# An adaLN block on one core: a prologue with its first batch split on VectorE, its third in pieces, and x loaded late

## The diff under test

VectorE splits q and k of batch 0 alone, all three parts; before, GpSimd did the first two. The loads of x for batches 4 to 6 are issued behind the stack DMAs of batch 0, those of the feed-forward weights behind batch 1's; batch 7 follows batch 2's stack, and batches 8 to 15 are loaded one for each iteration. The q and k of batch 2 are projected in pieces of 128 columns between the score matmuls of batch 0; ScalarE copies them to `RAW`, and GpSimd multiplies them by the tables, where VectorE did it before. GpSimd's memsets (`constants`) and `split_max` of batch 0 now come ahead of batch 2's turn and split. Batch 3 is normalised on GpSimd. The hardware loop is over iterations 2 to 9, SyncE's is unrolled, and `signs` is in iteration 10 in place of 9.

```diff
-FIRST_X = 4
+FIRST_X = 3
+LOOPED = (2, 10)
+FIRST_LATE = 7
...
-SIGNS, WIDE, NARROW = 9, 10, 11
+SIGNS, WIDE, NARROW = 10, 10, 11
...
-        X_CHUNKS = [0, 1, 2, 4, 8, 16]
+        X_CHUNKS = [0, 1, 2, 4, 7, 16]
...
@@ SyncE
-            load_x(3)
-            load_x(4)
-            sp.dma_start(U0[:, :, :], k0.rearrange("(s p) n -> p s n", s=2)).then_inc(ffn_loaded, 16)
-            sp.dma_start(U1[:, :, :], k1.rearrange("(s p) n -> p s n", s=BLOCKS)).then_inc(ffn_loaded, 16)
-            sp.dma_start(U2[:, :, :], k2.rearrange("(s p) n -> p s n", s=BLOCKS)).then_inc(ffn_loaded, 16)
+
+            def load_late(n):
+
+                sp.dma_start(X[:, n], x_v[:, n]).then_inc(x_late[n % RING], 16)
+
+            def load_weights():
...
+                if FIRST_LATE < 7 + b.known < BATCHES:
+                    load_late(7 + b.known)
...
-            for n in range(PROLOGUE):
-                whole_stack(Batch(0, n))
+            whole_stack(Batch(0, 0))
+            load_x(3)
+            whole_stack(Batch(0, 1))
+            load_weights()
             max_rows(Batch(0, 0))
+            whole_stack(Batch(0, 2))
+            load_late(FIRST_LATE)
             sp.wait_ge(norow_set, 1)
             iteration(Batch(0, 0))
-            with sp.Fori(0, 2) as turn:
-                for j in range(RING):
-                    iteration(Batch(turn, 1 + j))
-            for b in range(9, BATCHES):
+            for b in range(1, BATCHES):
                 iteration(Batch(0, b))
...
@@ GpSimd
+            def turn_copies(b):
+
+                pool.wait_ge(raw_copied, 2)
+                wait(pool, part1, b.known)
+                pool.tensor_tensor(TURNED[:, :, :], RAW[:, :, :], ROPE[:, :, :], ALU.mult).then_inc(turned_k, 1)
...
-            pool.wait_ge(turned_k, 1)
-            first_part(Batch(0, 0))
-            pool.wait_ge(sum_ready, 1)
-            pool.wait_ge(part1, 1)
-            second_part(Batch(0, 0))
-            deviation(Batch(0, 3))
             rotate_and_split(Batch(0, 1))
-            rotate_and_split(Batch(0, 2))
-            split_max(Batch(0, 0))
+            normalise(Batch(0, 3))
             for r in range(RING):
                 constants(r)
             pool.memset(NOROW[:, :], 0.0).then_inc(norow_set, 1)
+            split_max(Batch(0, 0))
+            turn_copies(Batch(0, 2))
+            rotate_and_split(Batch(0, 2))
             iteration(Batch(0, 0))
...
@@ ScalarE
             row_ones(2)
+            row_ones(3)
+            for n, (which, ready) in enumerate((("q", q_ready), ("k", k_ready))):
+                act.wait_ge(ready, PROLOGUE)
+                act.activation(RAW[:, n, :], START[which], ACT.Copy).then_inc(raw_copied, 1)
             copy_v(Batch(0, 2))
-            row_ones(3)
...
@@ VectorE
+            def rotate_and_split_first(b):
+
+                halves = TURNED[:, :, 0:SEQ], TURNED[:, :, SEQ:2 * SEQ]
+                parts = QKP[b.pair]
+                dve.wait_ge(turned_k, 1)
+                dve.tensor_tensor(parts[:, :, 0, :], *halves, ALU.add).then_inc(part1, 1)
+                dve.tensor_tensor(QK[:, :, :], *halves, ALU.add).then_inc(sum_ready, 1)
+                dve.wait_ge(part1, 1)
+                dve.wait_ge(sum_ready, 1)
+                dve.tensor_tensor(parts[:, :, 1, :], QK[:, :, :], parts[:, :, 0, :], ALU.subtract).then_inc(part2, 1)
+                dve.tensor_tensor(REST[:, :, :], QK[:, :, :], parts[:, :, 0, :], ALU.subtract).then_inc(rest_ready, 1)
+                dve.wait_ge(rest_ready, 1)
+                dve.wait_ge(part2, 1)
+                dve.tensor_tensor(parts[:, :, 2, :], REST[:, :, :], parts[:, :, 1, :], ALU.subtract).then_inc(part3, 1)
...
-            sum_parts(first)
-            measure(fourth)
-            normalise(third)
-            rest_part(first)
-            third_part(first)
-            dve.wait_ge(eye_loaded, 16)
-            dve.tensor_copy(EYEB[:, :], EYE[:, :]).then_inc(eyeb_set, 1)
+            rotate_and_split_first(first)
             turn_q(second)
             turn_k(second)
-            normalise(fourth)
+            normalise(third)
+            measure(fourth)
             for j in range(STEPS):
                 maxima(first, j)
-                if j == 1:
-                    turn_q(third)
-                    turn_k(third)
-                if j == 4 and DVE_AT["statistics"] > 1:
-                    measure(Batch(0, 4))
+                if j == 0:
+                    dve.wait_ge(eye_loaded, 16)
+                    dve.tensor_copy(EYEB[:, :], EYE[:, :]).then_inc(eyeb_set, 1)
             for j in range(LEAD):
                 maxima(second, j)
-            for n in range(5):
-                dve.wait_ge(x_loaded[n], 16)
+            measure(Batch(0, 4))
             iteration(Batch(0, 0))
+            iteration(Batch(0, 1))
...
@@ TensorE
-            first_pass(0, range(1, 3))
-            turn_x(Batch(0, PROLOGUE))
-            first_pass(0, range(3, STEPS))
+            for j in range(1, STEPS):
+                first_pass(0, range(j, j + 1))
+                if j <= 2 * TILES:
+                    project_piece(third, "q", WQ, q_ready, turned_q, 2, j - 1)
+                for piece in {5: (0, 1), 6: (2,), 7: (3,)}.get(j, ()):
+                    project_piece(third, "k", WK, k_ready, turned_k, 2, piece)
+            project_v(third)
+            turn_x(fourth)
             first_pass(1, range(0, 2))
-            turn_max(Batch(0, 0))
+            turn_max(first)
             first_pass(1, range(2, LEAD))
+            pe.wait_ge(raw_copied, 2)
             iteration(Batch(0, 0))
             pe.wait_ge(pick_loaded, 16)
             pe.wait_ge(ones_set, RING)
+            iteration(Batch(0, 1))
             with pe.Fori(0, 2) as turn:
                 for j in range(RING):
-                    iteration(Batch(turn, 1 + j))
-            for b in range(9, BATCHES):
+                    iteration(Batch(turn, LOOPED[0] + j))
+            for b in range(LOOPED[1], BATCHES):
                 iteration(Batch(0, b))
```

More of the change, by code:

```diff
@@ L133, in adaln_block @@
         SWAPPED = sb("SWAPPED", [LANES, 2, SEQ])
+        RAW = sb("RAW", [LANES, 2, 2 * SEQ])
         QK = sb("QK", [LANES, 2, SEQ])
@@ L184, in adaln_block @@
         FBANKS = S1_BANKS + S2_BANKS[0:1]
-        x_loaded = [sem(f"x_loaded{n}") for n in range(5)]
+        x_loaded = [sem(f"x_loaded{n}") for n in range(4)]
+        x_late = [sem(f"x_late{n}") for n in range(RING)]
         eye_loaded, wqk_loaded, wv_loaded, wo_loaded = sem("eye_loaded"), sem("wqk_loaded"), sem("wv_loaded"), sem("wo_loaded")
@@ L199, in adaln_block @@
         xhat_ready, xT_ready, hT_ready = sem("xhat_ready"), sem("xT_ready"), sem("hT_ready")
-        swapped = sem("swapped")
+        swapped, raw_copied = sem("swapped"), sem("raw_copied")
         q_ready, k_ready, v_ready, v_copied = sem("q_ready"), sem("k_ready"), sem("v_ready"), sem("v_copied")
@@ L252, in x_chunk @@
         def x_chunk(b):
-            return max(n for n in range(5) if X_CHUNKS[n] <= b)
+            return max(n for n in range(4) if X_CHUNKS[n] <= b)
         def layer_bank(g, layer, f):
@@ L284, in _ @@
             sp.dma_start(PICK[:, :, :], pick).then_inc(pick_loaded, 16)
-            load_x(3)
-            load_x(4)
-            sp.dma_start(U0[:, :, :], k0.rearrange("(s p) n -> p s n", s=2)).then_inc(ffn_loaded, 16)
-            sp.dma_start(U1[:, :, :], k1.rearrange("(s p) n -> p s n", s=BLOCKS)).then_inc(ffn_loaded, 16)
-            sp.dma_start(U2[:, :, :], k2.rearrange("(s p) n -> p s n", s=BLOCKS)).then_inc(ffn_loaded, 16)
+            def load_late(n):
+                sp.dma_start(X[:, n], x_v[:, n]).then_inc(x_late[n % RING], 16)
+            def load_weights():
+                sp.dma_start(U0[:, :, :], k0.rearrange("(s p) n -> p s n", s=2)).then_inc(ffn_loaded, 16)
+                sp.dma_start(U1[:, :, :], k1.rearrange("(s p) n -> p s n", s=BLOCKS)).then_inc(ffn_loaded, 16)
+                sp.dma_start(U2[:, :, :], k2.rearrange("(s p) n -> p s n", s=BLOCKS)).then_inc(ffn_loaded, 16)
             def slot_rows(b, slot):
@@ L734, in _ @@
             share_of_stack(4, part2)
+            share_of_stack(5, part3)
             copy_v(Batch(0, 1))
             copy_modulation()
-            share_of_stack(5, part3)
             modulate(Batch(0, 2))
             row_ones(2)
+            row_ones(3)
+            for n, (which, ready) in enumerate((("q", q_ready), ("k", k_ready))):
+                act.wait_ge(ready, PROLOGUE)
+                act.activation(RAW[:, n, :], START[which], ACT.Copy).then_inc(raw_copied, 1)
             copy_v(Batch(0, 2))
-            row_ones(3)
             modulate(Batch(0, 3))
@@ L770, in statistics @@
             def statistics(b):
-                if b.known is not None and b.known < 5:
+                if b.known is not None and b.known < FIRST_LATE:
                     dve.wait_ge(x_loaded[x_chunk(b.known)], 16)
+                else:
```

(28 more changed lines are left out.)

## The computation

```python
mod = (_silu(L0_c) @ L0_wmod).reshape(L0_c.shape[0], 6, 1, -1)
sa, ca, ga, sb, cb, gb = (mod[:, 0], mod[:, 1], mod[:, 2], mod[:, 3], mod[:, 4], mod[:, 5])
ga = (2 * (ga >= 0) - 1) * jnp.maximum(jnp.abs(ga), 0.25)
gb = (2 * (gb >= 0) - 1) * jnp.maximum(jnp.abs(gb), 0.25)
h = _layernorm(x, axis=-1) * (1 + ca) + sa
x = x + ga * _L0_attn_ref(h, L0_attn_w_q, L0_attn_w_k, L0_attn_w_v, L0_attn_w_o)
h = _layernorm(x, axis=-1) * (1 + cb) + sb
x = x + gb * _L0_ffn_ref(h, L0_ffn_k0, L0_ffn_k1, L0_ffn_k2, L0_ffn_s0, L0_ffn_s1, L0_ffn_s2)
# attention
q = _apply_rope((x @ w_q.T).reshape(b, s, H, HD), cos, sin)   # k alike, v without rope
att = jax.nn.softmax(jnp.einsum('bqhd,bkhd->bhqk', q, k) / jnp.sqrt(HD), axis=-1)
y = jnp.einsum('bhqk,bkhd->bqhd', att, v).reshape(b, s, H * HD) @ w_o.T
# feed-forward, kernels are +1 or -1
h = jax.nn.relu(s0 * (jnp.concatenate([x, -x], axis=-1) @ k0)) * 2
h = jax.nn.relu(s1 * (h @ k1)) * 2
h = s2 * (h @ k2)
```

## Where the time went without the edit

| What | Value |
|---|---|
| Time, median of three runs | 354.24 us (353.24 to 355.39) |
| Profiled execution: its time, its span | 353.63 us, 351.8 us |
| TensorE matmul, VectorE, ScalarE, GpSimd busy | 91%, 77%, 64%, 56% |
| Chain that ended last | TensorE 68%, GpSimd 8%, VectorE 7%, ScalarE 6%, issue 6%, DMA 3% |
| TensorE busy in 25 to 30, 30 to 35 and 35 to 40 us | 1.52, 2.33 and 3.12 us |
| Granted TensorE clock in the same stretches | 0.83, 0.50 and 0.50 |
| One transfer of `ST<-QKP` over the run (94 of them, 128 KB each) | 2.5 us median, issue to landing |
| `X<-in_x` of batches 8 to 15 (1024 KB) | 9.3 us from issue to landing |

### One profiled run, no edit

How to read it: one execution, slowest core, us unless ns; L and a number is a source line. 1 busy time by engine, 2 the same in 40 slices (tenths; PEclk the granted TensorE clock), 3 DMA queues, 4 the chain that set the end, 5 groups by cost and what they waited for, 6 DMA issues and landing times.

```text
span 351.8 us, 8631 instructions
## 1 busy us (share of the span) xinstructions
PE 319.1 (91%) x2873; PEld 191.1 (54%) x2873; DVE 269.3 (77%) x442; ACT 224.7 (64%) x450; POOL 195.4 (56%) x312
## 2 busy tenths in 40 slices
PE   2763799999999999999999999999989999999995
PEld 2640344445554444544554544445567878888883
DVE  3869798898898898899899899876356676677452
ACT  3250378787787787787787787876634645454442
POOL 4667656956966966969999968812112133023100
PEclk9986699999999999999999999999999999999998
DMA  6964054425325325225224244000000000000000
GB/s 193 298 137 104 10 173 114 105 47 122 89 62 125 79 58 131 70 64 133 69 70 122 50 101 101 9 9 3 0 0 32 7 22 30 30 0 30 30 32 30
DMA packets 39676, 25.43 MB, mean 72 GB/s; under 512 B 4048, under 2 KB 39264, under 8 KB 39520
## 3 DMA queue, kind: packets, MB, share of 16 engines
q1 hardware_dynamic: 39200, 24.80, 27.2%
q10 hardware_dynamic: 448, 0.27, 0.4%
HBM read 5.12 MB, written 2.11 MB: 21 GB/s over the span
## 4 chain that ended last, share of the span: by engine, by line
PE 68%; POOL 8%; DVE 7%; issue 6%; ACT 6%; DMA 3%; ACTq 0%; SPq 0%; DVEq 0%; POOLq 0%
PE OT L1152 14%; PE S L1118 11%; PE S L1271 8%; PE S L1272 8%; PE P L1080 4%; DVE NMAX L838 4%; PE S L1106 3%; PE P L1185 2%; PE P L1169 2%; ACT OTS L630 2%; PE P L1281 2%; PE S L1261 2%; PE P L1282 2%; PE P L1093 2%; ACT HT L598 2%
## 5 line engine op out<-in xcount | busy, mean ns | idle before, releaser
L838 DVE TENSOR_REDUCE NMAX<-S 128x4 f32<-128x1024 f32 x128 | 154.4, 1221 | 22.4 <-PE S L1106 20.6
L625 ACT ACTIVATE PT<-S 128x512 f32<-128x512 f32 x256 | 139.1, 600 | 20.9 <-PE S L1118 19.4
L1106 PE MATMUL S<-ST 64*128 64x256 bf16 x512 | 83.7, 282 | 7.2 <-DVE NMAX L838 6.9
L1118 PE MATMUL S<-ST 64*128 64x256 bf16 x512 | 84.5, 275 | 4.3 <-ACT PT L625 2.0
L1152 PE MATMUL OT<-PT,VS 128*32 128x256 f32 x1024 | 68.5, 385 | 0.2 <-ACT PT L625 0.2
L929 DVE SCALAR_TENSOR_TENSOR LO<-S,HI 128x512 fp32r<-128x512 f32 x64 | 41.9, 688 | 31.3 <-ACT HI L688 30.4
L1118 PEld LDWEIGHTS S<-ST 64*128 64x128 bf16 x512 | 33.0, 94 | 45.9 <-ACT PT L625 30.5
L1271 PE MATMUL S<-HI,W 128*128 128x512 f32 x128 | 51.8, 404 | 0.4 <-DVE LO L929 0.4
L688 ACT ACTIVATE HI<-S 128x512 fp32r<-128x512 f32 x56 | 30.8, 604 | 33.0 <-PE S L1272 31.0
L1272 PE MATMUL S<-LO,W 128*128 128x512 f32 x128 | 50.5, 395 | 0.0
L1152 PEld LDWEIGHTS OT<-PT,VS 128*32 128x32 f32 x1024 | 26.7, 109 | 24.9 <-issue 13.1
(11 more groups left out here) (129 smaller groups left out, 473.6 us busy)
## 6 DMA issues: line engine op xcount, KB each, us to landing
ST<-QKP SPq DMA_DIRECT2D x94, 128.0 KB, 2.5
SWAPPED<-TURNED SPq DMA_DIRECT2D x52, 64.0 KB, 2.0
out<-OUT SPq DMA_DIRECT2D x8, 256.0 KB, 2.1
X<-in_x SPq DMA_DIRECT2D x1, 1024.0 KB, 9.3
ST<-MROW SPq DMA_DIRECT2D x16, 64.0 KB, 2.1
GA<-gate_rows SPq DMA_DIRECT2D x1, 1024.0 KB, 4.5
ST<-NOROW SPq DMA_DIRECT2D x12, 64.0 KB, 2.1
ROPE<-in_rope SPq DMA_DIRECT2D x1, 512.0 KB, 4.0
```

The lines of the kernel that those rows point to most:

```text
L625: act.activation(PT[:, h % (2 * QUAD), :, :], S2[h % 2][:, :, :], ACT.Exp).then_inc(exp_ready, 1)
L838: dve.tensor_reduce(NMAX[:, b.pair, :, :, j].rearrange("p t a -> p a t"), S1[j % 2][:, :, :, :], AX.X, ALU.max, negate=True).then_inc(max_ ...
L1106: ins = pe.matmul(S1[j % 2][:, a, t, :], rows[:, 0, t * LANES:(t + 1) * LANES], rows[:, 1, :], start=True, stop=True)
L1118: ins = pe.matmul(S2[h % 2][:, t, :], rows[:, 1, t * LANES:(t + 1) * LANES], rows[:, 0, :], start=True, stop=True)
```

## Forecast, written ahead of the run

The prediction took the prologue up to the first shifted scores and GpSimd around iterations 9 to 11 to set the end. Its sum was 354.24 - 4.3 + 0.3 + 2.2 = 352.4 us, between 350.2 and 354.6.

## Measured

Run time went up by 0.64%.

The changed kernel takes 356.87 us (median of 10 runs, 355.11 to 359.27), the kernel before 354.4 us in the same runs. The ratio is 1.0064, with a 95% interval of 1.0041 to 1.0087: slower by 2.3 us of 354.4, between 1.5 and 3.1. The execution whose trace is read here took 357.66 us with a span of 355.9 us, so the two traces differ by 4.1 us and the medians by 2.5; part of what this one trace shows is not in every execution. One execution of the kernel before, of the 31 beside the first four experiments, took 594.1 us and counts as slow; it is in none of the ratios and spreads given here.

A forecast was written before the change was run, and what follows sets the result against it.

The forecast's parts named there:

- the sign operations: GpSimd, iteration 10: moved there from iteration 9, they lie nearly whole on a stretch GpSimd alone bounds; 2.2 us lost.
- In the steady iterations between them nothing is altered, so what the prologue gains there is carried on.: Between the prologue's first shifted scores and GpSimd around iterations 9 to 11: the prologue's gain, about 4.3 us, is kept.
- The prologue's gain: Prologue, up to the transfer of the maxima's row after 36.07 us: it starts about 4.3 us earlier.
- The first stack: Prologue: with loads moved behind it, its last part lands in 2.5 us, not 5.51, or 3.0 shorter.
- free for the first maximum: VectorE in the prologue: its first maximum starts near 19.3 us instead of 22.87, 3.5 us earlier.
- the third batch's turns: Prologue: two turns, 1.3 us, leave VectorE's maxima and go to GpSimd.
- a cast: Prologue: the cast of the identity costs 0.2 us.
- GpSimd's memsets: Prologue: a wait for them costs about 0.2 us.
- The third batch's stack: Late on GpSimd, it lands near 42.3 us, just when its scores are due: 0.3 us lost.
- The way named as the strongest to a slower end: Third stack 3 us late, sign operations cost 2.5 us, prologue gains only 3.5 as VectorE slows beside GpSimd: 356.2 us.

The follow-up runs named there:

- the first four experiments: Changed kernel with signs in iteration 1, 354.67 us; kernel before with signs in iteration 10, 356.56; changed kernel with gate rows behind the row, 356.1; with both edits, 353.75.
- both edits: Changed kernel with gate rows loaded behind batch 1's row of maxima and sign operations in iteration 1: 353.75 us, ratio 0.9981 to the kernel before.

## Afterwards

### Why the prediction was wrong

The prediction was 352.4 us, 4.0 us from the prologue less 2.2 us for the sign operations, with a range of 350.2 to 354.6; measured were 356.87 us against 354.4 us before, a ratio of 1.0064.

**The main cause of the measured slowdown is the move of the sign operations from GpSimd's iteration 9 to iteration 10.** Made alone in the kernel before it gave a ratio of 1.0069 (1.0041 to 1.0097), 2.4 us. Taken out of the changed kernel, by placing them in iteration 1, it gave back 2.3 us, to 0.9999. Without them GpSimd has 2.9 us to spare in iteration 9 before VectorE's maxima are done; from there to iteration 11 it works without a wait on the splits, the layer norms and the weights of the feed-forward net, and TensorE waits for it. The prediction had this, from the chain that ran on GpSimd alone, and put it at 2.2 us. That was right in mechanism and near in size: between the rows of maxima of batches 10 and 12 the traces show 2.2 us (29.29 against 27.08, in the changed kernel) and 2.55 us (29.30 against 26.75, in the kernel before).

**The step that failed is "In the steady iterations between them nothing is altered, so what the prologue gains there is carried on."** Marked by ScalarE's copy of each batch's row of maxima, the prologue did gain 2.82 us by batch 0 and kept 2.53 us to batch 1, but of that nothing is left in the median: without the cost of the sign operations the ratio is 0.9999 (0.9966 to 1.0033). By the runs:

- The broadcast of the gate rows, 1 MB, had been issued 2.7 us ahead of batch 1's row of maxima; in the changed kernel it was 2.0 us, with the third batch's stack, a load of x and the swaps issued just before it. The row took 5.29 us to land where it took 2.1. TensorE stood still for 2.7 us and then ran at half clock, and 3.9 us were gone in this trace; with the sign operations moved, and this load left in place, it was the same (17.23 us between the rows of batches 1 and 2, and 17.34 in the changed kernel, against 13.41 before). The diff doesn't touch this load; its neighbours moved. With the sign operations out of the way and this load behind the row the step took 13.28 us. That shows in a trace that the load's place costs time.
- The 5.29 us have two parts. Fifteen of the row's sixteen shares landed 3.43 us after the issue, and 2.0 us after it in all four kernels in which the gate rows were moved or split: these 1.4 us are the gate rows' doing. The last share came 1.9 us behind the others, behind a 16 KB transfer of the instruction queue that took 1.1 us; that this held it up is inferred. The Trainium skill, DMA: Bandwidth & Descriptors, section Queues, rings and completion order, says that each DMA engine takes the descriptors of a ring in order; by that rule the small row lines up behind the large transfer, and the traces agree: fifteen shares took 3.4 us behind it, 2.0 us when issued ahead of it.
- In the medians this is worth less than in that trace. Moving the load gave 1.1 us, and 0.6 us once the sign operations were out of the way; splitting it, 128 KB ahead of the row and 896 KB an iteration later, gave 1.0 us, and 1.2 us with the sign operations moved. Each of these differences is uncertain by 1.2 to 1.5 us, so none alone is clear of the noise; their mean is 1.0 us, by an estimate from those intervals uncertain by 0.8. The load behind the row met the next stack in one trace (TensorE waited 1.0 us), and in all four of these traces a row of maxima near 221 to 226 us landed in 3.0 to 3.6 us, its last share alone late. In an execution whose iteration 0 is slow the row is issued 1.3 us later (48.57 against 47.24) and should suffer less from the gate rows ahead of it; no trace shows this case. With the split load and the sign operations in iteration 1 the kernel took 353.1 us, ratio 0.9966 (0.9941 to 0.9991): this is what of the prologue's gain the runs could show, 1.2 us.
- The clock in iteration 0 differs from one execution to the next. The granted clock, of which 1.0 is full speed, was 0.50 from about 20 to 32 us in the traces of the changed kernel and of its five variants, while TensorE did the score matmuls and the pieces of projection without much pause. In three of these six it came back by 41 us, and batch 1's row followed batch 0's in 13.95 to 13.99 us; in the other three it rose near 32 us, fell back by 36 and stayed at half up to 45 us, and the step took 15.5 us. The kernel before has such a step too, 13.70 us in one trace; with the sign operations moved 14.84. That the change makes the longer stretch more frequent was not shown. The Trainium skill, TensorE: Matmul & The Clock Gate, Part 1, says that the number of matmuls at the low clock varies between runs of one kernel; the six traces, of programs that do the same up to 45 us, are in line with it.

**The prologue's gain was sized at 4.3 us and was 2.8 us.** Its mechanism was right, three terms were not and one was missing (its terms as stated add up to 4.4). The first stack was to land 3.0 us sooner for being alone in the queues, but took 3.65 us where 2.5 was assumed. VectorE was free for the first maximum at 19.26 us, as forecast, but had to wait for the scores to 20.33, so it came 2.5 us earlier and not 3.5. Taking the third batch's turns out of VectorE's maxima was to save 1.3 us, less 0.2 for a cast; from the first maximum to the split of batch 0's it took 10.56 us where it had taken 11.08, 0.5 us less. The cast took 0.65 us of the chain of waits, and TensorE at half clock, with a piece of projection between two pairs of scores, now paced the maxima: the chain shows 1.26 us for each such pair, where one maximum takes VectorE 1.22. The 0.2 us put down for GpSimd's memsets didn't arise: they ended 2.06 us before GpSimd was wanted. And 0.24 us went between the split and the copy of the row of maxima (1.95 us against 1.71), where TensorE came late to turn them.

**The third batch's stack was forecast at 42.3 us and 0.3 us late for its scores.** It landed near 43.7 us, and TensorE's weight loads waited 0.2 us for it. The changed kernel did lose 0.29 us between the rows of batches 0 and 1, but its chain of waits runs over VectorE there and not over this stack, so that the two sizes agree is not shown to be more than luck.

**The way named as the strongest to a slower end, 356.2 us, was off in its reasons.** It had the third stack late by 3 us for its scores, and that was 0.2. It had the prologue gain only 3.5 us because VectorE slows beside GpSimd; the gain was 2.8, for the reasons above. Of its cost of the sign operations, all of 2.5 us, the runs show 2.3 and 2.4. That its sum lies within 0.7 us of the 356.87 measured is luck.

What stays open: the runs account for the 2.3 us by the sign operations alone (2.3 and 2.4 us) and for the rest by a gain of the prologue that is lost again; how the lost 2.8 us divide over the gate rows, the clock and late last shares in a typical execution they don't settle, since each kernel has one trace and executions of one kernel spread over 2 to 5 us. What places the instruction transfers, and what brings the clock back, no run shows.

### What to carry to other kernels

When a prologue gets shorter, list every transfer that one queue issues between its end and the first wait of the loop, those that the diff leaves alone too: a small transfer that ends a wait must not stand behind a large one. Side work goes to an iteration whose engine idles before its deadline; look from deadline to deadline, since an engine with a busy share of 56% was the limit for some 30 us and 2.5 us of work moved there cost 2.4 us of time. A gain read from one trace at an early mark is to be checked at a mark behind every wait that follows. And before a late landing is put down to the transfers in front of it, look whether all sixteen shares were late or one.

### What the runs showed of the hardware

- TensorE's granted clock stayed at 0.50, the lower of its two levels (1.2 GHz), from 19.2 to 32.8 us in the changed kernel, although TensorE was busy for 6.00 of the 6 us from 26 to 32: score matmuls with float32 matmuls of 128 columns between them. In this trace the clock rose as TensorE's busy time fell. In three others it rose at 31.8 to 32.1 us, while TensorE was still busy (to 32.4 to 32.6 us), and with both edits only at 40.2 us. Windows of the changed kernel:

```profile
26.00:32.00 6.00, 6.00 (x33) 3.87 (x34) 4.32 (x4) 2.05 (x4) 3.71 (x17) 0.50 0.32 78
32.00:38.00 6.00, 4.20 (x28) 1.97 (x22) 5.84 (x9) 1.60 (x4) 5.78 (x5) 0.78 0.05 12
```

- With 1.5 MB of x and 0.45 MB of weights out of its way the last part of a stack still took 3.65 us to land, where the median over the run is 2.5.
- A 64 KB row issued 2.0 us behind 1 MB landed in 5.3 and 5.2 us (the changed kernel, and with the sign operations moved), fifteen of its sixteen shares in 3.4 and 3.6; issued 2.7 us behind 1 MB (the kernel before) it landed in 2.1 us, and 3.7 us behind 896 KB fifteen shares landed in 2.0 us.
- One share of sixteen can be late by itself: in eight of the 128 rows of maxima in the eight traces the last share landed 1.1 to 1.9 us behind the fifteen others, each time behind a 16 KB transfer of the instruction queue that took 0.9 to 1.5 us.
